# Where the tile of V's high parts lies among the attention layer's tiles

### Which function is being tuned?

```python
q = (x @ Wq).reshape(h, n, d)
k = (x @ Wk).reshape(h, n, d)
v = (x @ Wv).reshape(h, n, d)
a = jnp.einsum('hnd,hmd->hnm', q, k) * scale
a = a + spatial_encoding + edge_encoding          # both are adj here
mask = spatial_encoding == 0.0
a = jnp.where(mask, -1000000.0, a)
a = jax.nn.softmax(a, axis=-1)
a = jnp.where(mask, 0.0, a)
out = jnp.einsum('hnm,hmd->hnd', a, v)
out = out.transpose(1, 0, 2).reshape(n, h * d)
return out @ Wout
```

### Which lines change?

`vp_hi` is allocated after `shift` and before `col_max`, where before it was the first tile of the attention layer. Each partition of it holds 16 rows of 258 values of 4 bytes. Nothing else is touched: the instructions, their order and their semaphores are the same.

```diff
@@ layer1 @@
         kt_hi, kt_lo = g["kt_hi"], g["kt_lo"]
-        vp_hi, vp_lo = sb("vp_hi", [P, NT, VW], f32r), sb("vp_lo", [P, NT, D], f32r)
+        vp_lo = sb("vp_lo", [P, NT, D], f32r)
         qt_hi, qt_lo = ([g[f"qt0_{w}"], sb(f"qt_{w}1", [P, KT, BANK], f32r)] for w in ("hi", "lo"))
...
         run = sb("run", [P, RC, BANK])
         shift = sb("shift", [P, BANK])
+
+        vp_hi = sb("vp_hi", [P, NT, VW], f32r)
         col_max, quads = sb("col_max", [P, BANK // SQ]), [sb(f"quads{i}", [P, QUADS + 1, BANK // SQ]) for i in range(NB)]
```

### Where does the old version spend its time?

The page is one execution under the profiler, slowest core; times in us unless marked ns, Lnnn a source line. Parts: engine busy times, 40 slices in busy tenths (PEclk is TensorE's granted clock), DMA queues, the critical chain, the costliest instruction groups (busy, mean ns, idle before and its releaser), DMA issues.

```text
span 2147.0 us, 37678 instructions
## 1 busy us (share of the span) xinstructions
PE 2091.8 (97%) x14625; PEld 1945.6 (91%) x14625; DVE 1897.0 (88%) x2521; ACT 1010.3 (47%) x1432; POOL 706.0 (33%) x665
## 2 busy tenths in 40 slices
PE   7999988999999999999999999999999999999997
PEld 7999977888999999999999999999999999999997
DVE  6999979999889898989889888988898889898898
ACT  4788843333443444344434444444444443444345
POOL 0444567656321332134211522143214321332101
PEclk9999999999999999999999999999999999999999
DMA  5545345444323332333223433333233323332220
GB/s 166 186 153 171 123 166 186 163 152 158 113 94 97 110 118 94 103 104 123 95 98 99 127 99 99 99 119 108 99 97 115 114 90 103 112 114 90 88 89 30
DMA packets 98899, 250.43 MB, mean 117 GB/s; under 512 B 12296, under 2 KB 50960, under 8 KB 97328
## 3 DMA queue, kind: packets, MB, share of 16 engines
q1 hardware_dynamic: 78496, 180.42, 25.6%
q0 software_dynamic: 20240, 67.78, 9.7%
HBM read 210.39 MB, written 37.77 MB: 116 GB/s over the span
## 4 chain that ended last, share of the span: by engine, by line
PE 74%; DVE 7%; issue 4%; DMA 1%; ACT 0%; POOL 0%; DVEq 0%; SPq 0%; ACTq 0%; POOLq 0%
PE l_acc L1222 10%; PE l_acc L1224 10%; PE l_acc L1223 10%; PE l_score L1167 10%; PE l_score L1169 10%; PE l_score L1168 10%; PE l_extra L1169 5%; PE l_extra L1167 5%; PE l_extra L1168 5%; DVE l_pt_lo L1388 1%; DVE l_ring L1457 1%; DVE l_ring L1520 1%; DVE l_run L1470 1%; DVE xt L1520 1%; DMA bias_scratch<-bias_t 0%
## 5 line engine op out<-in xcount | busy, mean ns | idle before, releaser
L1222 PE MATMUL l_acc<-l_vp_hi,l_pt_hi 128*128 128x258 f32 x1984 | 563.8, 284 | 6.4 <-DVE l_pt_lo L1388 3.4
L1224 PE MATMUL l_acc<-l_vp_hi,l_pt_lo 128*128 128x258 f32 x1984 | 559.9, 282 | 0.0
L1223 PE MATMUL l_acc<-l_vp_lo,l_pt_hi 128*128 128x256 f32 x1984 | 557.2, 281 | 0.0
L1084 POOL TENSOR_TENSOR l_w_lo<-w_raw,l_w_hi 128x512 fp32r<-128x512 f32 x182 | 284.1, 1561 | 819.3 <-ACT l_w_hi L1268 818.1
L1288 ACT ACTIVATE l_ring<-l_ring 128x1024 f32<-128x1024 f32 x163 | 173.0, 1061 | 537.4 <-DVE l_ring L1520 537.4
L1222 PEld LDWEIGHTS l_acc<-l_vp_hi,l_pt_hi 128*128 128x128 f32 x1984 | 375.0, 189 | 11.6 <-DVE l_pt_lo L1388 4.9
L1223 PEld LDWEIGHTS l_acc<-l_vp_lo,l_pt_hi 128*128 128x128 f32 x1984 | 377.4, 190 | 3.2
L1224 PEld LDWEIGHTS l_acc<-l_vp_hi,l_pt_lo 128*128 128x128 f32 x1984 | 375.2, 189 | 0.0
L1288 ACT ACTIVATE xt<-xt 128x1024 f32<-128x1024 f32 x91 | 96.6, 1061 | 322.7 <-DVE xt L1520 322.7
L1520 DVE TENSOR_TENSOR l_ring<-l_ring,l_shift 128x1024 f32<-128x1024 f32 x163 | 221.5, 1360 | 0.6
L1388 DVE TENSOR_TENSOR l_pt_lo<-l_ring,l_pt_hi 128x1024 fp32r<-128x1024 f32 x165 | 207.3, 1256 | 2.0 <-ACT l_pt_hi L1304 1.5
(11 more groups left out here) (261 smaller groups left out, 4977.6 us busy)
## 6 DMA issues: line engine op xcount, KB each, us to landing
l_bias_t<-bias_scratch SPq DMA_DIRECT2D x149, 512.0 KB, 3.3
bias_t<-bias_scratch SPq DMA_DIRECT2D x75, 512.0 KB, 3.3
adj_n<-in_adj_dram SPq DMA_DIRECT2D x8, 2048.0 KB, 9.1
at_scratch<-l_raw SPq DMA_DIRECT2D x64, 256.0 KB, 2.3
w_raw<-in_L_gnn_Wv_dram POOLq DMA_DIRECT2D x64, 256.0 KB, 3.3
w_raw<-in_L_gnn_Wq_dram POOLq DMA_DIRECT2D x60, 256.0 KB, 3.3
w_raw<-in_L_gnn_Wk_dram POOLq DMA_DIRECT2D x56, 256.0 KB, 3.3
l_bias_t<-at_scratch SPq DMA_DIRECT2D x42, 256.0 KB, 3.0
```

The costliest lines, as they stand in the source:

```text
L1084: nc.gpsimd.tensor_tensor(lo, w_raw[w % 2][:], hi.bitcast(f32), ALU.subtract).then_inc(w_lo_pool, 1)
L1222: nc.tensor.matmul(o[:, 0:VW], pt_hi[p % 2][:, rc, rows], v_hi, start=first, stop=False)
L1223: nc.tensor.matmul(o[:, 0:D], pt_hi[p % 2][:, rc, rows], v_lo, start=False, stop=False)
L1224: return nc.tensor.matmul(o[:, 0:VW], pt_lo[p % 2][:, rc, rows], v_hi, start=False, stop=end)
```

### How fast was the old version?

| what | before |
|---|---|
| median of three runs | 2147.96 us |
| the profiled execution, its time | 2148.77 us |
| the profiled execution, its span | 2147.0 us |
| TensorE matmuls busy | 2091.8 us (97%) |
| VectorE busy | 1897.0 us (88%) |
| ScalarE busy | 1010.3 us (47%) |
| GpSimd busy | 706.0 us (33%) |
| chain that ended last: TensorE, VectorE | 74%, 7% |

### What did the forecast say?

The prediction took TensorE to bound the kernel in the attention layer. Gains of 4, 2.7 and 3.9 us made 10.7 us at most; half was taken, giving 2143.0 us, between 2132 and 2151.

### Faster or slower?

New time over old: 0.9968, so close to no change.

The kernel after takes 2139.64 us (median, 2137.87 to 2143.21), the kernel before 2147.37 us in the same comparison (2145.12 to 2148.88). The ratio is 0.9968, with an interval of 0.9958 to 0.9977: faster by 0.32%, or 7.7 us. The profiled execution has a span of 2137.3 us. The change added two lines, so line 1167 of before is 1169 here, and so on.

What follows compares the result with a forecast made beforehand.

Steps and rivals of the forecast that it cites:

- the only lever: Attention layer: TensorE busy 300.00 of 300.00 us, so only its own pace, or a large change of VectorE's, moves the end.
- natural experiment: Score matmuls with the same keys from two query buffers: 394 ns from the shifted buffer, 391 ns from the other.
- this term: Score matmuls from the shifted query buffer: 512 x 3 matmuls give back about 2.7 ns each, 4 us.
- the extension: Matmuls of half the columns gain 1.35 ns each: V's low parts 2.7 us, the projections 3.9 us.
- offset from a 512-byte grid: Layer's tiles behind V's high tile: standing 128 bytes off the grid was taken to slow their matmuls; 10.7 us at most.
- The sum of 10.7 us: Most that could be gained: 4 us from scores, 2.7 us from V's low parts, 3.9 us from projections.
- the doubt about the place: Score matmuls' difference may come from place in memory, not offset; then nothing is gained. Half taken; no separate chance given.
- the three outcomes: Whole kernel: faster by over 0.2%, chance 0.43; within 0.2%, 0.46; slower by over 0.2%, 0.11.
- The fear that sharing one alignment makes operands collide: Some 8,000 matmuls of 256 columns take 1 ns more each, about 2156 us; slower by over 0.2% had chance 0.11.

### Why the prediction came out as it did

- That TensorE's own pace was the only lever held. It is busy for 300.00 of 300.00 us before and after, VectorE's additions take 1221 and 1222 ns, and the large groups of ScalarE and GpSimd take the same within 0.5%.
- That the two query buffers are a natural experiment held. The own one's matmuls fell from 394 to 391 ns, the other's stayed at 391.
- The size of this term was low. The prediction put it at 4 us, from the difference of two durations, 2.7 ns. A duration spans the next matmul's start, and its ends are modelled; the starts show 3.6 ns, which makes 5.6 us.
- The step that failed is the extension: half the penalty on every matmul of half the columns, 2.7 us from V's low parts and 3.9 us from the projections. V's three groups together went from 358.3 to 358.0 ns (0.7 us), the projections from rows of x stayed at 358.8. One reason is in the layout. The prediction took the offset from a 512-byte grid as the cost, with the layer's tiles off it and the keys on it; in fact the keys stand 128 bytes off it. And V's low parts and the weights that go with them, and likewise the projections' two operands, move together, so their distance was a multiple of 512 before and after. With every tile of the kernel moved by 128 bytes the time was 2138.31 us, as low as after the change: where all tiles stand by a grid did not matter.
- The layout is not the whole reason. The prediction left V's high parts out because their tile kept its remainder, but the softmax weights that go with them moved, by 128 bytes. Their matmuls went from 121.2 to 120.2 and from 118.9 to 119.2 ns. A row of that tile has 1032 bytes, so each row starts 8 bytes further by 512; the first row, at distance 0 after the change, took 121.4 and 116.9 ns where it had taken 120.7 and 115.6. So in matmuls of 256 and 258 columns no run shows a clear cost of the distance, and why they lack it stays open.
- That 2143.0 us came within 3.4 us of the 2139.64 us measured is in part luck. The sum of 10.7 us held 6.6 us for matmuls of half the columns, where at most about 0.7 us came, and halving it for the doubt about the place offset that. The whole sum would have given about 2137.3 us, too fast. Of the three outcomes, a change within 0.2% had been given the highest chance, 0.46; the gain of 0.32% belongs to the one with 0.43.
- The fear that sharing one alignment makes operands collide was the wrong way round for the scores, which are fast where it is shared, and empty for the projections, which stayed at 358.8 ns. The doubt about the place in memory is settled too. With V's high tile put back in front and 384 bytes of padding behind it, the kernel took 2142.08 us, 0.9972 of before.

What the stationary operand does at that moment shows in the two traces. This is the timeline of the kernel before, TensorE's matmuls and its weight loads (PEld):

```profile
1199.93 0.39 PE L1168 MATMUL l_score<-l_qt_lo,kt_hi 128*128 128x512 f32 x1
1199.94 0.19 PEld L1169 LDWEIGHTS l_score<-l_qt_hi,kt_lo 128*128 128x128 f32 x1
1200.17 0.39 PE L1169 MATMUL l_score<-l_qt_hi,kt_lo 128*128 128x512 f32 x1
1200.17 0.19 PEld L1167 LDWEIGHTS l_score<-l_qt_hi,kt_hi 128*128 128x128 f32 x1
```

While one matmul streams its queries, the weights of the next are loaded: the load starts 0.01 us after the matmul or together with it. The last score matmul of a step from the shared query buffer tells apart a matmul's own weights and those loaded beside it: its own keys are at distance 0, but the weights loaded beside it belong to the layer's tiles. It took 232.5 ns from start to start before (96 of them) and 226.7 after; the same matmul followed by more keys took 229.3 and 229.7 ns. Followed by V's high tile, which stands at the same remainder in both kernels, it took 232.6 and 226.8 ns, so it is not the next moving tile that makes the difference. So the moving operand's distance to the weights being loaded counts, and 128 such matmuls at 5.8 ns make 0.7 of the 0.9 us that the shared buffer gained without having moved. It does not explain everything: the last score matmul from the layer's own buffer has weights at distance 0 loaded beside it in both kernels, and still took 230.5 ns before and 226.7 after. So something else counts too, its own keys or the matmul ahead of it; which of them, no run shows. The Trainium skill, on its page SBUF — State Buffer (section "A bandwidth-pool intuition that's wrong"), gives weight loads a second, independent read port of TensorE. By that alone the distance would cost nothing, and the trace does not agree: 5.8 ns hang on where the weights loaded beside the matmul start. Where the two reads meet, no run here shows.

### What carries over to other kernels?

Where TensorE is the bound and is never idle, compare twin groups, the same matmuls from two buffers: a difference of 1% in duration pointed here at the layout, and start times gave its size. For matmuls like these of 512 columns, put tiles whose size is no multiple of 512 bytes behind the others, or pad them, so that moving tiles and the weights that are loaded beside them start at the same remainder. Count only the pairs whose distance the change alters, not all the tiles that it moves, and take the cost for shorter matmuls from rows of their own: here those of 258 columns gained 1.0 ns at most.

### What was not expected of the hardware?

Moving every tile by 128 bytes had no effect on the kernel's time (2138.31 us), while the distance of the score matmuls' operands had: 228 to 229 ns for 512 columns at a distance of 0 by 512, and 230 to 233 ns at 32, 64, 128, 256 and 384 bytes, at a granted clock of 1.00 throughout. Matmuls of 256 and 258 columns showed little of it, 118 to 121 ns at either distance. VectorE, whose tiles moved as well, showed nothing of it: its bias additions took 1220 to 1222 ns in both layouts.
